# Attention with ALiBi: stack copies for two groups at a time, reciprocal and accumulator copy moved, near bias of twelve heads multiplied on GpSimd

**Profile.** The page is one execution under the profiler, slowest core; times in us unless marked ns, Lnnn a source line. Parts: engine busy times, 40 slices in busy tenths (PEclk is TensorE's granted clock), DMA queues, the critical chain, the costliest instruction groups (busy, mean ns, idle before and its releaser), DMA issues. The chain is left out here.

```text
span 1439.2 us, 25149 instructions
## 1 busy us (share of the span) xinstructions
PE 1218.0 (85%) x7476; PEld 844.4 (59%) x7477; DVE 773.5 (54%) x1848; ACT 561.8 (39%) x867; POOL 313.1 (22%) x272
## 2 busy tenths in 40 slices
PE   4699898989889898138999999788399999999895
PEld 2455555556556564127888887556266666667563
DVE  7467475766657572225888877463132222222477
ACT  2065464656556557002223223222133333333353
POOL 5030211112020300232222311047700000000475
PEclk8599999999999999568999999889699999999998
DMA  8334434343434350851122200056211212212354
GB/s 140 80 97 109 109 89 117 88 125 89 127 87 129 96 142 32 251 210 45 59 60 59 58 15 15 30 194 241 87 55 61 66 62 66 66 58 69 107 175 135
DMA packets 93661, 140.29 MB, mean 97 GB/s; under 512 B 18800, under 2 KB 59488, under 8 KB 93040
## 3 DMA queue, kind: packets, MB, share of 16 engines
q1 hardware_dynamic: 84272, 102.95, 26.1%
q0 software_dynamic: 9344, 36.78, 7.9%
HBM read 61.54 MB, written 44.30 MB: 74 GB/s over the span
## 5 line engine op out<-in xcount | busy, mean ns | idle before, releaser
L563 DVE TENSOR_REDUCE mx<-ps_ring 128x1 f32<-128x512 f32 x512 | 326.0, 682 | 114.8 <-PE ps_ring L429 112.7
L517 ACT ACTIVATE probs<-ps_sc 128x1024 f32<-128x1024 f32 x256 | 254.8, 1025 | 178.2 <-PE ps_sc L419 114.7
L429 PE MATMUL ps_ring<-km,qm 48*128 48x512 f32 x512 | 216.6, 487 | 38.5 <-DVE mx L563 26.8
L1602 PE MATMUL ps_up<-expert_w,xT 128*128 (+1 forms) x416 | 202.0, 609 | 12.4 <-ACT xT L1658 12.4
L1618 PE MATMUL ps_y<-expert_w,hT 128*128 (+1 forms) x832 | 201.9, 387 | 3.4 <-ACT hT L1670 3.4
L429 PEld LDWEIGHTS ps_ring<-km,qm 48*128 48x128 f32 x512 | 97.0, 194 | 147.8 <-DVE mx L563 80.6
L407 PE MATMUL ps_sc<-qs,ks 64*128 64x256 f32 x1024 | 166.2, 302 | 14.2 <-DMA qs<-mneg 14.2
L1618 PEld LDWEIGHTS ps_y<-expert_w,hT 128*128 128x128 f32 x832 | 153.6, 195 | 21.5 <-ACT hT L1670 3.8
L391 PE MATMUL ps_o<-probs,v 128*32 128x512 f32 x1024 | 142.4, 628 | 13.6 <-ACT oT L497 13.4
L1754 DVE TENSOR_TENSOR pre<-ps_up,b 128x512 f32<-128x512 f32 x104 | 71.9, 691 | 148.6 <-PE ps_up L1602 146.0
L1583 POOL DMA_INDIRECT got<-routed_scratch,slot x64 | 63.0, 985 | 325.6 <-DMA routed_scratch<-yrow 306.0
(11 more groups left out here) (216 smaller groups left out, 1838.9 us busy)
## 6 DMA issues: line engine op xcount, KB each, us to landing
slots_scratch<-zeros POOLq DMA_DIRECT2D x8, 1152.0 KB, 6.5
xrow<-slots_scratch SPq DMA_DIRECT2D x72, 128.0 KB
routed_scratch<-yrow SPq DMA_DIRECT2D x72, 128.0 KB, 1.7
qs<-qkhi SPq DMA_DIRECT2D x128, 64.0 KB, 2.2
ks<-qkhi SPq DMA_DIRECT2D x128, 64.0 KB, 2.3
o_scratch<-oT SPq DMA_DIRECT2D x32, 256.0 KB, 2.2
expert_w<-in_rw_dram POOLq DMA_DIRECT2D x2, 4096.0 KB, 27.1
xT<-in_xT_dram SPq DMA_DIRECT2D x8, 512.0 KB, 3.7
```

Source lines behind the costliest of these rows:

```text
L429: pe.matmul(ps_ring[:, bank, :], qm[side(e):side(e) + SUB + HD, 2 * q + jj, P * qt:P * qt + P], km[side(e):side(e) + SUB + HD, 2 * q + jj, ...
L517: act.activation(probs[:, kt, f, :], ps_sc[:, 2 * f:2 * f + 2, :].rearrange("p a b -> p (a b)"), ACT.Exp).then_inc(exp_done, 1)
L563: dve.tensor_reduce(mx[:, q % 2, c:c + 1], ps_ring[:, bank, :], AX.X, ALU.max, negate=True).then_inc(mx_done, 1)
L1602: m = pe.matmul(ps_up[:, par, :], xT[:, k, :], w1[:, e, k, :], start=k == 0, stop=k == KC - 1)
```

**Timings so far.**

| what | value |
|---|---|
| median of 3 runs | 1434.39 us (1433.25 to 1438.68) |
| profiled execution, its span | 1440.96 us, 1439.2 us |
| attention stage | from 0 to about 575 us |
| TensorE busy between 100 and 520 us | 52.67 to 56.50 of every 60 us |
| VectorE busy there | 38.44 to 39.90 of every 60 us |
| ScalarE busy there | 32.27 to 35.24 of every 60 us |
| GpSimd busy there | 7.24 to 12.04 of every 60 us |
| granted TensorE clock there | 0.94 to 0.97 |
| stack copies issued in the start | 64, one after the other, from 17.12 to 61.11 us |
| first scores of the first batch | 63.75 us |

**Reference program.**

```python
q, k, v = split_heads(x @ Wqkv + bqkv)                     # B, L, 16 heads, 16
scores = einsum('bqhd,bkhd->bhqk', q, k) / sqrt(16)
scores += slopes[h] * -abs(pos[None, :] - pos[:, None])    # ALiBi
probs = softmax(scores)
out = einsum('bhqk,bkhd->bqhd', probs, v).reshape(B, L, D) @ Wout + bout
```

**Change tried.** Stack copies move four heads (two groups) in one DMA, 32 a batch instead of 64, in another order of the sync engine's queue; the row of maxima is one DMA instead of two. The reciprocal moves from group 1, unit 5 to group 2, unit 6. P.V runs later by one to two units, and the accumulator is copied ahead of unit 3's exponential. In groups 1 to 3 the near matmuls are gone; GpSimd multiplies the diagonal blocks of `probs` by tables `near_exp` made once in the start. The splits of the projections stand between these multiplies, two projections move, and the start loads and prepares less.

```diff
-    (1, 0): [("qk", 1)], (1, 2): [("mt", 0)], (1, 4): [("qk", 2)], (1, 7): [("qk", 3)],
-    (2, 2): [("mt", 0)], (2, 3): [("v", 0)],
+    (1, 0): [("qk", 1)], (1, 2): [("mt", 0)],
+    (2, 1): [("qk", 2)], (2, 2): [("mt", 0)], (2, 3): [("v", 0)], (2, 7): [("qk", 3)],
...
-RECIP = (1, 5)
+RECIP = (2, 6)
+SPLITS = {(1, 0): (0, 1), (2, 1): (2,), (3, 0): (3,)}
...
 @block.sync
-        def from_source(dst, e, row, q, src, w):
-            g, r = q // 2, 64 * (q % 2) + 32 * e
-            to = dst[side(e) + row:side(e) + row + HD, 2 * q:2 * q + 2, :]
-            return sp.dma_start(to.bitcast(F32), src[r:r + 32, 2 * g + w, :].bitcast(F32))
+        def from_source(dst, e, row, g, src, w):
+            to = dst[side(e) + row:side(e) + row + HD, 4 * g:4 * g + 4, :]
+            return sp.dma_start(to.bitcast(F32), src[side(e):side(e) + 64, 2 * g + w, :].bitcast(F32))
...
-        for q in range(NQ):
-            sp.wait_ge(mrows_done, 2 * (q + 1))
-            max_stack_loads(0, q, True)
-            stack_loads(0, q, True)
+        for g in range(2):
+            sp.wait_ge(mrows_done, 4 * (g + 1))
+            max_stack_loads(0, g, True)
+            stack_loads(0, g, True)
         sp.wait_ge(rows_in, 64)
         mrow_load(0, 0)
...
-            for q in range(1, NQ):
-                mrow_load(q, NQ * b + q)
-                if not last:
-                    max_stack_loads(b + 1, q - 1, False)
-                    stack_loads(b + 1, q - 1, False)
-                if not first and q == 1:
-                    den_load(b - 1)
...
-                o_store(NQ * b + q - 1)
+            mrow_load(1, NQ * b + 1)
+            if not first:
+                stack_loads(b, 1, False)
+            if not last:
+                max_stack_loads(b + 1, 0, False)
+            mrow_load(2, NQ * b + 2)
+            o_store(NQ * b)
+            if not first:
+                den_load(b - 1)
+            if not last:
+                stack_loads(b + 1, 0, False)
+            mrow_load(3, NQ * b + 3)
+            o_store(NQ * b + 1)
+            if not last:
+                max_stack_loads(b + 1, 1, False)
...
 @block.gpsimd
+        def bend(b, q, kt):
+            f = kt // 2
+            pool.wait_ge(exp_done, 2 * KT * (NQ * b + q) + 2 * kt + f + 1)
+            cut = slice(P * (kt % 2), P * (kt % 2) + P)
+            block = probs[:, kt, f, :].rearrange("p (j c) -> p j c", j=QUAD)[:, :, cut]
+            pool.tensor_tensor(block, block, near_exp[:, q - 1, kt // 2, :, :], ALU.mult).then_inc(bent, 1)
...
+            for q in range(1, NQ):
+                for kt in range(KT):
+                    bend(b, q, kt)
+                    if not last:
+                        for w in SPLITS.get((q, kt), []):
+                            split(b + 1, w, False)
+            clear_slots(b)
...
 @block.tensor
             pe.wait_ge(exp_done, 2 * n + 2)
+            if q:
+                pe.wait_ge(bent, ...)            # the multiply of this key block
...
-            on_diagonal = f == kt // 2
+            on_diagonal = q == 0 and f == kt // 2
...
-                    if u == 1 and not (first and q == 0):
-                        pv(t - 1, (q - 1) % NQ, KT - 1, False)
-                    elif u % 2 and u > 1:
+                    if u in (0, 2) and not (first and q == 0):
+                        pv(t - 1, (q - 1) % NQ, KT - 2 + u // 2, False)
+                    elif u in (4, 6):
...
-                        pv(t, q, u // 2 - 1, first and q == 0)
+                        pv(t, q, u // 2 - 2, first and q == 0)
...
 @block.scalar
+        for h in range(QUAD, H):
+            m = act.activation(near_exp[:, h // QUAD - 1, :, h % QUAD, :], near_tile[:, :, :], ACT.Exp, scale=ALIBI[h])
+        m.then_inc(near_exp_done, 1)
...
+                    if u == 3 and not (first and q == 0):
+                        o_copy(NQ * b + q - 1, first and q == 1)
                     act.wait_ge(scores_done, unit(b, q, u) + 1)
...
-                    if u == 2 and not (first and q == 0):
-                        o_copy(NQ * b + q - 1, first and q == 1)
```

More of the change, by code:

```diff
@@ L54 @@
        for kind, arg in [("max", 0), ("max", 1)] + JOBS.get((qd, u), [])]
-START = ([(0, 0, "qk", w) for w in range(4)] + [(0, u, "max", e) for u in range(UNITS) for e in range(2)] + [(0, 0, "v", 0)]
+START = ([(0, 0, "qk", w) for w in range(4)] + [(0, 0, "v", 0)] + [(0, u, "max", e) for u in range(UNITS) for e in range(2)]
          + [(1, u, "max", e) for u in range(2) for e in range(2)] + [(0, 0, "mt", 0)]
@@ L83, in attention_phase @@
     km = sb("km", [P, 2 * NQ, L], F32R)
-    slope = sb("slope", [P, 2 * NQ], F32)
-    mrows = sb("mrows", [P, 2, L], F32)
+    mtable = sb("mtable", [P, 2 * L + 2 * NQ], F32)
     near_base = sb("near_base", [P, 2, 2, P], F32)
-    near_hi = sb("near_hi", [P, NQ, 2, 2, 2, P], F32R)
-    near_lo = sb("near_lo", [P, NQ, 2, 2, P], F32R)
+    near_tile = sb("near_tile", [P, 2, P], F32)
+    near_exp = sb("near_exp", [P, NQ - 1, 2, QUAD, P], F32)
+    near_hi = sb("near_hi", [P, 2, 2, 2, P], F32R)
+    near_lo = sb("near_lo", [P, 2, 2, P], F32R)
     pick_half = sb("pick_half", [P, 2, P], F32R)
@@ L112, in attention_phase @@
     near_done = sem("near_done")
+    near_exp_done = sem("near_exp_done")
+    bent = sem("bent")
     full = {k: sem(f"{k}_full") for k in ("qk", "v", "mt")}
@@ L119, in attention_phase @@
     lo_done = sem("lo_done")
-    mstack_in = [sem(f"mstack_in{q}") for q in range(NQ)]
-    stack_in = [sem(f"stack_in{q}") for q in range(NQ)]
+    mstack_in = [sem(f"mstack_in{g}") for g in range(2)]
+    stack_in = [sem(f"stack_in{g}") for g in range(2)]
     mrow_in = [sem(f"mrow_in{q}") for q in range(NQ)]
@@ L134, in attention_phase @@
     split_may_run = sem("split_may_run")
+    mrows = mtable[:, 0:2 * L].rearrange("p (w c) -> p w c", w=2)
+    slope = mtable[:, 2 * L:2 * L + 2 * NQ]
     w_stage = probs[:, 0, 0, :].rearrange("p (k w f) -> p k w f", k=KC, w=4)
     pick_stage = probs[:, 0, 1, 0:2 * P].rearrange("p (h c) -> p h c", h=2)
-    near_stage = probs[:, 2:4, :, :].rearrange("p a b c -> p (a b c)").rearrange(
-        "p (q j k h c) -> p q j k h c", q=NQ, j=2, k=2, h=2)
+    near_stage = probs[:, 2, 0, :].rearrange("p (j k h c) -> p j k h c", j=2, k=2, h=2)
     block = block_ctx.enter_context(nc.Block())
@@ L217, in max_stack_loads @@
+        def max_stack_loads(b, g, first):
             if not first:
-                sp.wait_ge(mx_done, 2 * UNITS * (NQ * (b - 1) + q + 1))
+                sp.wait_ge(mx_done, 2 * UNITS * (NQ * (b - 1) + 2 * g + 2))
                 sp.sem_inc(stack_is_free, 1)
-            sp.wait_ge(hi_done, 4 * b + 2 * (q // 2) + 2)
+            sp.wait_ge(hi_done, 4 * b + 2 * g + 2)
             for e in range(2):
-                from_source(qm, e, SUB, q, qkhi, 0).then_inc(mstack_in[q], 16)
-                from_source(km, e, SUB, q, qkhi, 1).then_inc(mstack_in[q], 16)
@@ L225, in stack_loads @@
-        def stack_loads(b, q, first):
+                from_source(qm, e, SUB, g, qkhi, 0).then_inc(mstack_in[g], 16)
+                from_source(km, e, SUB, g, qkhi, 1).then_inc(mstack_in[g], 16)
+        def stack_loads(b, g, first):
             if not first:
-                sp.wait_ge(scores_done, UNITS * (NQ * (b - 1) + q + 1))
+                sp.wait_ge(scores_done, UNITS * (NQ * (b - 1) + 2 * g + 2))
                 sp.sem_inc(stack_is_free, 1)
-            sp.wait_ge(lo_done, 4 * b + 2 * (q // 2) + 2)
+            sp.wait_ge(lo_done, 4 * b + 2 * g + 2)
@@ L230, in stack_loads @@
             for e in range(2):
                 for row, src, w in ((0, qkhi, 0), (1, qklo, 0), (2, qkhi, 0), (0, qkhi, 1), (1, qkhi, 1), (2, qklo, 1)):
-                    from_source((qs, ks)[w], e, RB + HD * row, q, src, w).then_inc(stack_in[q], 16)
+                    from_source((qs, ks)[w], e, RB + HD * row, g, src, w).then_inc(stack_in[g], 16)
         def mrow_load(q, t):
             sp.wait_ge(free["mt"], t + 1)
-            for e in range(2):
-                sp.dma_start(qs[side(e) + MROW:side(e) + MROW + 1, 2 * q:2 * q + 2, :].bitcast(F32),
-                             mneg[8 * e:8 * e + 8, q % 2, :].bitcast(F32)).then_inc(mrow_in[q], 16)
+            sp.dma_start(qs[MROW:P:64, 2 * q:2 * q + 2, :].bitcast(F32), mneg[:, q % 2, :].bitcast(F32)).then_inc(mrow_in[q], 16)
@@ L278, in row @@
                 o_store(NQ * b - 1)
-            for q in range(1, NQ):
-                mrow_load(q, NQ * b + q)
-                if not last:
-                    max_stack_loads(b + 1, q - 1, False)
-                    stack_loads(b + 1, q - 1, False)
-                if not first and q == 1:
-                    den_load(b - 1)
[L286 to L289, removed]
-                o_store(NQ * b + q - 1)
+            mrow_load(1, NQ * b + 1)
[13 more added lines that the diff above has]
+                max_stack_loads(b + 1, 1, False)
+            if not first:
+                rec_store(b - 1)
             if not last:
```

(110 more changed lines are left out.)

5 lines of the change are left out of this document (2 added, 3 removed).

**Predicted.** The prediction took TensorE to set the attention loop's pace, close before VectorE. Four terms summed to 74 us, 1434 - 74 = 1360 us; a few us allowed for later stacks and rows gave 1362 us, range 1340 to 1388.

**Effect.** Run time went down by 4.1%.

The kernel after takes 1374.83 us (median of 4 runs, 1369.17 to 1378.99) against 1433.82 us beside it: a ratio of 0.9585, 95% interval 0.9539 to 0.9631. It is 59 us faster, inside the range that was predicted. The profiled execution took 1369.17 us, span 1367.4 us. It is the fastest of the four, and the profiled execution before, 1440.96 us, lies above all its timed runs, so the two traces lie 72 us apart where the medians lie 59 apart.

The account below looks back on a forecast made before the run.

Parts of the forecast that it names:

- its first sentence: Attention loop: TensorE sets the pace, close before VectorE; two key blocks' units take 2.70 us where no projection stands between.
- its four terms: Near bias 32 us, waits for denominators and maxima about 22, start about 12, copied accumulator 8; sum 74 us.
- The later reciprocal: Seven reciprocals: one group later the denominators should have landed, ending waits of VectorE and TensorE; about 22 us.
- The near matmuls: Near bias leaves three of four groups: 0.46 us a key block, about 4 us a batch, 32 us over eight.
- That second step: In about half of a batch's 12 blocks VectorE then binds and only its 0.22 us idle are gained.
- The accumulator copied ahead: TensorE's wait for the copied accumulator, 12.1 us in 30 pieces, should mostly vanish: 8 us.
- The start: With 32 copies the row's issue follows the maxima, ending TensorE's 12.3 us wait: about 12 us.
- GpSimd's room: GpSimd gains 96 multiplies, priced by its 1.30 us subtraction, about 15.6 us a batch, and has room.
- The rival: Multiply in a group's last two key blocks delays P.V: over 80 us lost, about 1445 us; slower, chance 0.05.
- The 2 us allowed for later stacks: Splits behind the multiplies make the second pair of groups' stacks and rows later: a few us, 1360 to 1362.

**Why the prediction held its range, and where its reasons fell.**

**The main cause: the sync engine's queue set the pace of the kernel before, and the change halved the stack copies that it issues.** The forecast was 1362 us, range 1340 to 1388, and 1374.8 us were measured. But its first sentence, that TensorE sets the pace with VectorE close behind, was wrong for the kernel before, and the queue is not among its four terms. Before, the sync engine issued 64 stack copies a batch at 0.63 us, 40 us of a batch's 64 us, with the row of maxima for each group behind 16 of them; it waited for only 50.9 of 360 us in the middle of the stage, nearly all of it once a batch, for the next batch's split. Its issues and that one wait make up the 64 us. After, it issues 32 copies of twice the size at the same 0.6 us each, and waits for 180.2 of 360 us, while TensorE is busy for 342.8 us of them against 325.9 before. With 32 DMAs of 16 single numbers a batch added beside the large copies, and nothing else, the kernel took 1411.1 us, 36.2 us more than the 1374.8 us of the change (about 34 us by the ratios to the kernel before beside each), while the DMA engines' busy share fell from 0.75 to 0.34. And with the later reciprocal, the missing near matmuls and the earlier copy of the accumulator together in the kernel before, but its 64 copies and their order kept, it took 1453.7 us, slower than the 1436.7 us beside it, with 58.8 us of waits for the row. One of these three, the accumulator's, cost 7.8 us by itself. The Trainium skill's page "Perfetto Trace Analysis", section "What "DMA-bound" means", lists this case: a kernel may be bound by the issuing engine's sequencer, whose track is then solid with DMA slices. The trace before agrees: from 229.19 to 273.87 us the track is nearly solid, and then it stands still for 9.5 us.

**The later reciprocal, priced at 22 us: alone it gave nothing.** The trace showed VectorE waiting 29.6 us for denominators, in six of seven reciprocals, and TensorE waiting 26.8 us for maxima, most of it behind them; the prediction took that wait for time to be won. Moved alone, the kernel took 1438.3 us against 1436.0 us, a ratio of 1.003 (1.0006 to 1.0055): TensorE's wait turned into 34.1 us of waiting for the rows of maxima. The denominators came late because their load stands behind 16 copies in the same queue; the wait was a sign of the queue, not a cause of its own.

**The near matmuls, priced at 32 us: worth some 9 to 14 us here.** Leaving them out of the kernel before gave about 10 us (1426.5 us). Put back into the kernel after, in place of GpSimd's multiplies, they cost 14.1 us between the medians (1388.9 us), and about 9 us by the ratios to the kernel before beside each, whose intervals overlap. The prediction took 0.46 us for half of the blocks, and for the other half, where VectorE binds, the 0.22 us that VectorE sits idle. That second step failed: the 0.22 us stay without the near matmuls. A block without a projection takes 2.69 to 2.70 us with the near matmuls and without them, four maxima of 2.48 us and 0.21 us until the next maximum is there. What is gained lies about the projections of the next batch, where VectorE waits for TensorE: between two reciprocals of one batch (277.14 to 333.96 us after, 286.40 to 345.53 us with the matmuls back) five such steps are 0.35 to 0.48 us longer with the near matmuls, and the batch is 2.3 us longer.

**The accumulator copied ahead, priced at 8 us: alone it cost 0.5%.** TensorE's 12.1 us for the copy did vanish. But the last P.V of a batch now runs in unit 2 of the next batch's first group, and VectorE may overwrite `v` only after it: 21.8 us of waits in seven pieces, which hold the ring of banks and cost TensorE 6.2 us, in the kernel after too. Alone the kernel took 1443.8 us (ratio 1.005, 1.0028 to 1.0072).

**The start, priced at 12 us: 0.6 us of the wait went.** With 32 copies in place of 64, the row of maxima was to be issued as soon as the maxima were there, and TensorE's wait of 12.3 us for it to go. The issue did follow the maxima, at 42.89 us. But issue is not landing: 32 copies of 128 KB, 4 MB, stood ahead and moved at 107 to 129 GB/s with the DMA engines over nine tenths busy (32 to 60 us), so the wait was still 11.7 us and scores began at 62.55 us after 63.75 before. With twelve copies moved behind the row, scores began at 50.18 us and the kernel took 1367.0 us, 7.8 us less than the change as it stands.

**GpSimd's room: right.** The prediction said that GpSimd can take 96 multiplies at the price of an old subtraction, 1.30 us. They took 1.28 us each and held TensorE for 1.5 us in all. The rival, in which P.V waits for the multiply in the last two key blocks of each group, did not occur. The 2 us allowed for later stacks fit the 1.7 us of waits for them from 100 to 460 us.

So that the sum came near the time is luck: a term that was missing, the queue, stood in for terms that were not there. Two comparisons can be set beside each other, though they need not add: 36 us for the issues and 9 to 14 us for the near matmuls, of about 60. The rest was not taken apart: the large copies alone, or the new order of the queue alone, in the kernel before were not run.

**What to carry to other kernels.**

Count what the queue that issues DMAs does in one round of the loop, as for any engine; an engine's wait for a DMA may be the queue's time, and then moving the work that waits, as with the reciprocal here, only moves the wait to the next thing in the same queue. A wait in the list shows what ended last, not what the loop would gain without it: two such waits and one piece of busy time, priced at 22, 8 and 32 us, alone changed the medians by 2 us up, 8 us up and 10 us down. And a DMA that is needed soon must be early in bytes, not only in issues.

**What the runs showed of the hardware.**

- An issue from the sync engine mostly cost 0.58 to 0.60 us for 16 single numbers, for a copy of 64 KB and for one of 128 KB alike (0.63 us from one copy to the next); a copy of 64 KB with eight destination rows took 0.70 us, and the store of 256 KB from 128 partitions 0.35 us. So the time of an issue did not follow the bytes.
- Large copies issued one right after the other moved hardly more in sum: from 100 to 460 us the kernel before had a DMA share of 0.41 at 109 GB/s, the one after 0.75 at 122 GB/s, and with the empty issues between the same copies 0.34 at 113 GB/s. So a high DMA share did not mean more bytes; the median landing of a score copy rose from 2.2 to 6 us or more.
- In two stretches, copies with eight destination rows moved at 72 and 107 GB/s with a DMA share of 0.49 and 0.54, and in one those with 16 rows at 119 GB/s with 0.92. The Trainium skill's page "DMA: Bandwidth & Descriptors", section "Why a DMA increments its semaphore by 16 and not by 1", says that the number of engines of a DMA is the largest up to 16 that divides the slowest dimension of both sides, which is 8 for eight rows; the trace agrees, with little more than half of the share.
- A wait cost TensorE more than its length, through the clock. In the kernel before it stood still for 4.13 us until 231.21 us, behind VectorE's wait for the denominators. From 232 to 236 us the granted clock was 0.50, its level of 1.2 GHz, and the matmuls of one key block's P.V took 1.93 us against 1.06 us before the wait; from 238 us it was 1.00 again. The mean from 100 to 460 us was 0.99 in the kernel after, 0.95 before and 0.94 with the empty issues. Four runs of the kernel after go from 1369.17 us at a mean clock of 0.933 to 1378.99 us at 0.922.
